# Zero products in TensorE's waits, and the centred residual summed in its own bank

## The diff under test

Three things are done.

1. More zero products: groups that existed grow, and new ones stand ahead of further waits, in the scan's every step and at the ends of the parts.
2. Ahead of four of the norms ("ffn1", "moe1", "causal", "band") the centred residual is no longer made from the finished `xT`. The bank `six[1]` takes `center @ xT` of the old residual, and the products that form the block's output are made a second time into that bank with centred weights (`centered_wo`, prepared on VectorE), or, behind a route, with `center` on `r2`. The norm reads that bank. The `xf` of the rope attention is also summed in its bank, with an identity product on `h`.
3. No barrier stands ahead of a route or of those four norms. The addition to `xT` behind a route goes from GpSimd to VectorE.

```diff
+        def joined(n):
+            nxt = parts[n + 1] if n + 1 < len(parts) else (None, None)
+            return nxt[1] == "route" or (nxt[1] == "norm" and nxt[0] in FOLDED)
...
-        FILL_SOLVE, FILL_MIX, FILL_KEYS = (3, 5), (3, 10, 8, 5), 9
-        FILL_X, FILL_SQUARE, FILL_INVERSE, FILL_SCALE = 0, 2, 3, 2
+        FILL_START = 10
+        FILL_SOLVE, FILL_MIX, FILL_KEYS = (6, 9, 9, 3, 2), (3, 17, 18, 8, 3, 3, 2), 9
+        FILL_FIRST, FILL_STATE = 1, 3
+        FILL_X, FILL_SQUARE, FILL_INVERSE, FILL_SCALE = 0, 3, 5, 4
+        FILL_TAIL, FILL_ROUTE, FILL_ROPE = (3, 3, 3), (3, 4, 5, 7), (3, 4)
...
+        OUT_STEPS = (2, 6, 17)
...
-                eng.drain().then_inc(part_done, 1)
-                eng.wait_ge(part_done, 4 * (n + 1))
+                if not joined(n):
+                    eng.drain().then_inc(part_done, 1)
+                    eng.wait_ge(part_done, 4 * barriers(n))
...
                 def project_out(g):
                     if g == 0:
                         pe.wait_ge(*due("max_done", UNITS))
+                        if kind == "rope":
+                            mm(six[0], ident[:, :], h, stop=False)
+                        else:
+                            mm(six[1], center[:, :], xT[:, :], stop=False)
+                            pe.wait_ge(wo_centered, 1)
                     pe.wait_ge(*due("cn_ready", g + 1))
-                    m = mm(six[0], w[pre + "_wo"][:, g * P:(g + 1) * P], cn[:, g, :], start=(g == 0), stop=(g == G - 1))
+                    if kind != "rope":
+                        m = mm(six[1], centered_wo[pre][:, g, :], cn[:, g, :], start=False, stop=(g == G - 1))
+                        if g == G - 1:
+                            m.then_inc(sig["centered"], 1)
+                    m = mm(six[0], w[pre + "_wo"][:, g * P:(g + 1) * P], cn[:, g, :], start=(g == 0 and kind != "rope"),
+                           stop=(g == G - 1))
...
+                    if u - UNITS in OUT_STEPS:
+                        project_out(OUT_STEPS.index(u - UNITS))
                 weigh_values(G * steps // 2 - 1)
-                for g in range(G - 1):
-                    project_out(g)
                 sum_weights(G - 1)
+                fill(FILL_TAIL[0])
                 spread_sums(G - 1)
+                fill(FILL_TAIL[1])
                 project_out(G - 1)
+                fill(FILL_TAIL[2])
...
                 routed(E_FF - 1)
+                fill(FILL_ROUTE[2])
                 norm_sums(1)
+                mm(six[1], center[:, :], xT[:, :], stop=False)
                 norm_spread(1)
+                fill(FILL_TAIL[1])
+                pe.wait_ge(*due("r2_ready", 1))
+                mm(six[1], center[:, :], r2, start=False).then_inc(sig["centered"], 1)
...
                     for n in range(1, 5):
                         step = 8 * tp + 2 * (n - 1)
+                        fill(FILL_SOLVE[0 if n == 1 else 4], mi)
...
+                    for _ in range(FILL_FIRST):
+                        mm(banks[:, 4, P:L], zeros_b[:, 0:P], zeros_b[:, P:L], start=False, stop=False)
                     pe.wait_ge(*due("u2_ready", i + 1))
                     mm(su, kt_all[r, t, :], u2[r, t % 2, :], start=False, stop=False).then_inc(sig["su_ready"], 1)
+                    for _ in range(FILL_STATE):
+                        mm(banks[:, 0, P:L], zeros_b[:, 0:P], zeros_b[:, P:L])
...
             def route(kind):
+                dve.wait_ge(*due("squared", 1))
+                dve.tensor_copy(xf, six[0]).then_inc(sig["xf_ready"], 1)
                 inverse(NT, cx[:, 0:NT], 1e-6)
```

More of the change, by code:

```diff
@@ L216, in lay_out @@
     return {k: np.ascontiguousarray(v) for k, v in a.items()}
-DELTA_WORDS, WORK_WORDS = 25200, 15632
+DELTA_WORDS, WORK_WORDS = 25200, 15642
 WEIGHT_ORDER = ("ff_", "cb_", "lo_", "cl_", "wi_", "mo_")
@@ L238 @@
         va_ready=1, p_ready=32, cs_ready=4, km_pool=8),
-    "route": dict(var_ready=2, rstd_ready=2, gate_ready=1, mid_ready=4, wT_ps=1, wbc_ready=8, expert_done=8, inverse_step=6,
+    "route": dict(xf_ready=1, var_ready=2, rstd_ready=2, gate_ready=1, mid_ready=4, wT_ps=1, wbc_ready=8, expert_done=8, inverse_step=6,
         inverse_ready=2, fl_ready=1, gate_step=19, w_ready=1, glu_done=4, wT_ready=1, hw_ready=8, y2_ready=1,
@@ L434, in hybrid_network @@
         cl_m, cl_c, cl_o = W.take(H), W.take(2), W.take(1)
+        centered_wo = {"cb": Arena(work, 13100).take(G, P)}
+        wo_mean = Arena(work, 13100 + G * P).take(G)
         W = Arena(work)
@@ L452, in hybrid_network @@
         negtop = W.take(2, 1)
+        centered_wo["wi"] = W.take(G, P)
         W = Arena(work, stage_temps)
@@ L472, in hybrid_network @@
         r2 = W.take(L)
+        assert W.at <= 13100
         loop_names = """centered ln_squared ln_copied ln_var ln_deviation_ready ln_inverse_ready ln_inverse_step inverse_step ln_rstd ln_done squared var_ready deviation_ready inverse_ready rsx_ready rstd_ready rc_step
@@ L480, in hybrid_network @@
             s1_ready max_done mt_ready qa_ready s2_ready p_ready pv_done cs_ready sums_ready rc_ready rinv_ready
-            cn_ready out_ready cl_proj cl_evac cl_step cl_ps cl_act
+            cn_ready out_ready xf_ready cl_proj cl_evac cl_step cl_ps cl_act
             fl_ready gate_ready gate_step gate_act w_ready wT_ps wT_rounded wT_ready mid_ready silu_ready glu_done wbc_ready early_ready
@@ L491, in hybrid_network @@
         sig = loop_sems
-        loaded_norm, loaded_solve, loaded_mix, loaded_late, stored, prepared, prep_act, state_zero, down_loaded, part_done, zeroed, values_clear, masks_rounded, tiles_set = (
+        loaded_norm, loaded_solve, loaded_mix, loaded_late, stored, prepared, prep_act, state_zero, down_loaded, part_done, zeroed, values_clear, masks_rounded, tiles_set, wo_summed, wo_centered = (
             sem(n) for n in ("loaded_norm", "loaded_solve", "loaded_mix", "loaded_late", "stored", "prepared", "prep_act",
                              "state_zero", "down_loaded", "part_done", "zeroed", "values_clear",
-                             "masks_rounded", "tiles_set"))
+                             "masks_rounded", "tiles_set", "wo_summed", "wo_centered"))
         counted = {}
@@ L513, in hybrid_network @@
             elif s[:3] == "ffn":
-                parts += [("rope", "attend"), ("rope", "route")]
+                parts += [("rope", "attend"), (s, "route")]
             elif s[:3] == "moe":
@@ L518, in hybrid_network, with barriers, centered_in @@
                 parts.append((s, "attend"))
+        FOLDED = ("ffn1", "moe1", "causal", "band")
+        def joined(n):
+            nxt = parts[n + 1] if n + 1 < len(parts) else (None, None)
+            return nxt[1] == "route" or (nxt[1] == "norm" and nxt[0] in FOLDED)
+        def barriers(n):
+            return sum(not joined(i) for i in range(n + 1))
+        def centered_in(kind):
+            return six[1] if kind in FOLDED else mi
         MOE_DIFF = 15
@@ L631, in _ @@
                 load(w[k], k, loaded_late)
-            sp.wait_ge(part_done, 4 * (1 + max(n for n, p in enumerate(parts) if p[1] == "route")))
+            sp.wait_ge(part_done, 4 * barriers(parts.index(("band", "norm"))))
             load(mo_down, "mo_down", down_loaded)
-            sp.wait_ge(part_done, 4 * len(parts))
+            sp.wait_ge(part_done, 4 * barriers(len(parts) - 1))
             sp.dma_start(out, xT[:, :]).then_inc(stored, 16)
@@ L665, in norm @@
             def norm(kind):
-                fill(FILL_X)
-                mm(mi[:, :], center[:, :], xT[:, :]).then_inc(sig["centered"], 1)
+                if kind not in FOLDED:
+                    fill(FILL_X)
+                    mm(mi[:, :], center[:, :], xT[:, :]).then_inc(sig["centered"], 1)
                 fill(FILL_SQUARE)
@@ L694, in attend @@
                     mm(six[2][0:64, :], w["ff_wc"], h).then_inc(sig["rope_in"], 1)
+                    fill(FILL_ROPE[0], cx)
                     pe.wait_ge(*due("kvc_done", 1))
@@ L705, in project @@
                     if kind == "rope":
+                        if i == 0:
+                            fill(FILL_ROPE[1], cx)
                         pe.wait_ge(*due("rope_done", key + 1))
@@ L965, in project_out @@
                         pe.wait_ge(*due("diff_ready", 8))
+                        pe.wait_ge(*due("far_step", 16))
+                        mm(six[1], center[:, :], xT[:, :], stop=False)
+                        pe.wait_ge(wo_centered, 2)
                     pe.wait_ge(*due("cn_ready", g + 1))
+                    m = mm(six[1], centered_wo["wi"][:, g, :], wcn[:, g, :], start=False, stop=(g == G - 1))
+                    if g == G - 1:
+                        m.then_inc(sig["centered"], 1)
                     m = mm(banks[:, 0, :], w["wi_wo"][:, g * P:(g + 1) * P], wcn[:, g, :], start=(g == 0), stop=(g == G - 1))
@@ L997, in attend_window @@
                         project_out(n - UNITS_W - 1)
+                fill(FILL_TAIL[1], banks[:, 2, :])
```

(45 more changed lines are left out.)

## The computation

```python
x = L0_attn_a_hidden_states
x = x + _L0_attn_a_ref(_layernorm(x), ...)   # delta rule: solve, scan, mix      "delta"
x = x + _L0_ffn_ref(_layernorm(x), ...)      # rope attention, then routed experts "ffn0"
x = x + _L0_attn_b_ref(_layernorm(x), ...)   # causal attention                  "causal"
x = x + _L0_ffn_ref(_layernorm(x), ...)      # "ffn1"
x = x + _L1_attn_a_ref(_layernorm(x), ...)   # band attention                    "band"
x = x + _L1_ffn_ref(_layernorm(x), ...)      # "moe0"
x = x + _L1_attn_b_ref(_layernorm(x), ...)   # window attention                  "window"
x = x + _L1_ffn_ref(_layernorm(x), ...)      # "moe1"

# the tail of an ffn block:
x1 = _rmsnorm(src + attention(src) @ Wo, norm1_w)      # src is the layer-normed input
out = _rmsnorm(x1 + shared(x1) + routed(x1), norm2_w)
```

## The kernel as it stood

| what | value |
|---|---|
| time, median of 3 runs | 942.34 us (940.28 to 953.14) |
| profiled execution: its own time, and its span on the slowest core | 943.32 us, 941.5 us |
| spans of the 8 cores | 932.2 to 941.5 us |
| mean granted TensorE clock of that core | 0.891 |
| busy: TensorE, VectorE, ScalarE, GpSimd | 89%, 47%, 35%, 11% |
| chain that ended last: TensorE, VectorE, ScalarE, issue | 64%, 12%, 4%, 5% |
| zero products of the `fill` and `stay_warm` kind in one group | 247, 62.0 us, mean 354 ns |

### One profiled run, no edit

The page is one execution under the profiler, slowest core; times in us unless marked ns, Lnnn a source line. Parts: engine busy times, 40 slices in busy tenths (PEclk is TensorE's granted clock), DMA queues, the critical chain, the costliest instruction groups (busy, mean ns, idle before and its releaser), DMA issues.

```text
span 941.5 us, 9898 instructions; the slowest of 8 cores (932.2 to 941.5 us)
## 1 busy us (share of the span) xinstructions
PE 837.7 (89%) x3779; PEld 447.6 (48%) x3779; DVE 446.3 (47%) x883; ACT 327.0 (35%) x497; POOL 100.5 (11%) x119
## 2 busy tenths in 40 slices
PE   5888888978999888998999888999999989789998
PEld 2577844433444434563444343565444445543443
DVE  1165522144983444762688253553433237824322
ACT  1353211212466304443445521543402255424121
POOL 0074500013000002000100000100100033100000
PEclk9877955777999898999899988998899997979999
DMA  7930000000000000000000001100000000000000
GB/s 192 277 119 1 1 1 1 0 1 0 1 1 1 0 1 0 2 1 1 1 0 1 1 1 42 48 1 1 1 0 1 0 1 1 2 0 1 0 1 11
DMA packets 10404, 16.79 MB, mean 18 GB/s; under 512 B 3890, under 2 KB 6964, under 8 KB 9844
## 3 DMA queue, kind: packets, MB, share of 16 engines
q1 hardware_dynamic: 10356, 16.16, 5.8%
HBM read 15.89 MB, written 0.26 MB: 17 GB/s over the span
## 4 chain that ended last, share of the span: by engine, by line
PE 64%; DVE 12%; issue 5%; ACT 4%; POOL 2%; POOLq 0%; ACTq 0%; DVEq 0%; PEldq 0%
PE banks L642 60%; DVE work L1591 5%; ACT work L2014 1%; ACT L2014 1%; PE banks L786 1%; POOL work L2407 1%; PE banks L746 1%; POOL km L2458 1%; ACT sq L2014 1%; PE banks L677 1%; PE banks L792 0%; DVE delta L1921 0%; PE banks L662 0%; POOLq L605 0%; DVE hT L1469 0%
## 5 line engine op out<-in xcount | busy, mean ns | idle before, releaser
L2014 ACT ACTIVATE work<-banks 128x512 f32<-128x512 f32 (+8 forms) x266 | 176.1, 680 | 286.9 <-PE banks L642 280.0
L642 PE MATMUL banks<-work,weights 128*128 128x512 f32 (+3 forms) x440 | 218.2, 625 | 6.2 <-DVE work L1801 2.3
L642 PE MATMUL banks<-delta 128*128 128x128 f32 (+7 forms) x700 | 121.9, 361 | 19.8 <-DVE delta L1921 5.9
L642 PEld LDWEIGHTS banks<-work,weights 128*128 128x128 f32 (+2 forms) x440 | 82.4, 197 | 107.8 <-issue 90.3
L1591 DVE TENSOR_REDUCE work<-banks 128x1 f32<-128x512 f32 (+3 forms) x192 | 113.3, 621 | 28.7 <-PE banks L642 27.5
L642 PEld LDWEIGHTS banks<-delta 128*128 128x128 f32 (+2 forms) x700 | 92.2, 224 | 48.3 <-issue 28.1
L642 PE MATMUL banks<-km,qs 128*128 128x512 f32 (+5 forms) x224 | 95.1, 451 | 7.8 <-DVE work L1591 2.7
L1859 DVE TENSOR_TENSOR work<-work,banks 128x512 f32<-128x512 f32 x64 | 44.0, 688 | 100.5 <-ACT work L2014 76.9
L642 PE MATMUL banks<-hT,weights 128*128 128x512 f32 x156 | 83.0, 644 | 2.8 <-POOLq L605 1.7
L642 PE MATMUL banks<-qa,km 128*128 128x512 f32 (+5 forms) x256 | 72.0, 374 | 0.4
L642 PE MATMUL banks<-work 128*32 128x512 f32 (+8 forms) x778 | 68.7, 412 | 2.7 <-ACT work L2014 2.6
(11 more groups left out here) (259 smaller groups left out, 794.5 us busy)
## 6 DMA issues: line engine op xcount, KB each, us to landing
weights<-in_mo_gate SPq DMA_DIRECT2D x1, 2048.0 KB
weights<-in_mo_up SPq DMA_DIRECT2D x1, 2048.0 KB
weights<-in_mo_down SPq DMA_DIRECT2D x1, 2048.0 KB, 7.7
weights<-in_ff_w SPq DMA_DIRECT2D x1, 1024.0 KB
delta<-in_de_taps SPq DMA_DIRECT2D x1, 768.0 KB, 6.6
delta<-in_levels SPq DMA_DIRECT2D x1, 320.0 KB, 6.2
delta<-in_band_qk SPq DMA_DIRECT2D x1, 320.0 KB
delta<-in_band_kq SPq DMA_DIRECT2D x1, 320.0 KB
```

What stands on the lines that cost most here:

```text
L642: return pe.matmul(o, lhsT, rhs, start=start, stop=stop, skip_group_check=True)
L2014: return act.activation(o, i, fn, **k)
```

## Timing with the edit

Change in run time: +1.1%.

The changed kernel took 962.88 us in the median of 21 runs (949.29 to 1034.86), the kernel before 943.77 us in the median of 21 (939.89 to 1012.03). The ratio is 1.0114 with a 95% interval of 1.0091 to 1.0136, so the change costs some 11 us. The ratio leaves out runs in which a die was disturbed, of which the changed kernel had more; that is why its median stands further off than the ratio says.

What follows compares the result with a forecast made beforehand. TensorE was taken as the bound, busy 89% of the span, with some 205 us at 1.2 GHz. Gains of 6 + 8 + 16 + 10 = 40 us, taken as 36, gave 906 us, range 886 to 926 us.

Steps and rivals of the forecast that it cites:

- That TensorE's clock is worth time: Whole kernel: TensorE, busy 89% of the span, spends about 0.22 of 941.5 us, some 205 us, at 1.2 GHz.
- That the zero products lift the clock in the scan: Scan: added zero products raise the clock from 0.50; 16 steps at about 0.4 us give 6 us.
- The way to the other side: Clock stays low at fills, scan steps lengthen 0.7 us, normalisations overrun: about 957 us; over 2% slower had chance 0.03.
- Zero products in solve and mix: Solve and mix parts: the added zero products were put down as a gain of 8 us.
- The zero products elsewhere: Outside scan, solve and mix: fills remove half of about 80 us at the low clock, gaining about 16 us.
- The fold: Folded residual behind routes and causal attention, and rope attention's dropped addition and barrier: 5 + 2.5 + 3, about 10 us.

## Review

### Why the prediction was wrong

The forecast was 906 us, 36 us faster; the kernel became 1.1% slower. The main cause is the scan: its four zero products per step ran at 1.2 GHz, did not lift the clock, and stood in TensorE's queue ahead of the state product and of the next step. The scan grew from 39.1 to 58.6 us. The prediction had named this way, at about 957 us, and given a kernel slower by over 2% a chance of 0.03. Without those four products and with the rest of the change the kernel took 929.67 us, a ratio of 0.985 to the kernel before; with them alone added to the kernel before it took 961.52 us, 1.0215 of it.

- **That TensorE's clock is worth time** was right. The low clock took 0.22 of the span before and 0.14 after (twice 1 - 0.928). The mix with its norm fell from 50.3 to 55.3 us by core to 46.0 to 46.5 us (49.2 us on one core) in the changed kernel without the scan's zero products; on core 0 the granted clock in it went from 0.68 to 0.91.
- **That the zero products lift the clock in the scan, worth 6 us,** is the step that failed. Its 0.4 us per step came from two state updates, one with a wait of 0.99 us and one with 1.44 us, read as a high and a low clock. Both stood at 0.50; the waits differ because the work of a step changes in groups of four. Where the clock was really lifted, a step with zero products took 2.33 us against 2.64 us without them at the low clock, so 0.3 us: the size was near by luck. What failed outright is that the zero products would raise the clock. In the scan four of 384 columns per step left the granted clock at 0.50 on all steps, although the profile showed TensorE busy for 20.00 of 20 us. The clock had fallen before they could act, just behind the pause between solve and scan: TensorE was busy for 0.09 us of the 1 us from 115 us, and the clock was at 0.60 in the mean of the 1 us from 117 us and at 0.50 from 118 us, when the scan's first zero product had just begun. The kernel before had the same pause and the same fall; that the pause caused it was not tried. With twelve per step it rose to 1.00 within a few steps; with twelve in the first four steps and three in the others it rose and stayed, a step with three took 2.3 us instead of 3.9 to 4.1 us, and the kernel took 923.9 us in its one run. So the zero products were too few to lift a clock that was low at the entry, and enough once it was up. Lifting it had its price: scan and mix together took 87.7 us that way, and 85.2 us with no zero products in the scan at all.
- **The way to the other side** had the mechanism, a clock that stays low and products that lengthen each step, but priced it at 0.7 us per step and 11 us. It measured 1.3 us per step and 19.5 us: the four hold TensorE's queue for 1.50 us per step in the timeline, and only about 0.2 us of that was hidden, as TensorE had only 0.4 us of idle time ahead of a step's first product. Its other half, that the longer groups overrun in every normalisation and cost 14 us, did not happen; they won time.
- **Zero products in solve and mix, 8 us,** was right in sum: with the scan left alone the mix and its norm gave 4 to 9 us by core, 6 in the mean, and the solve 3 us in the mean. On core 0 the solve's clock rose from 0.84 to 0.91 and it took 104.4 us instead of 104.8 us; why a higher clock moved it so little was not tried.
- **The zero products elsewhere, 16 us,** were over-sized. All zero products outside the scan, solve and mix included, are the difference between the changed kernel without the scan's zero products (0.985) and the fold alone (0.9985), about 13 us where 24 had been put down. Behind the delta block the time at 1.2 GHz, summed over windows of 4 us as twice what each lacks of a clock of 1.00, fell from 96 us (80 had been put down) to 41 us, but mainly ffn1 turned it into time, 146.5 to 139.9 us; the window stage kept its dips (31 of the 41 us lie in it and just behind it).
- **The fold, 10 us,** gave 1.4 us by the ratio, with an interval from 0 to 3.1 us (the fold alone measured 940.76 us against 941.76). Behind a route the 2.4 us forecast were there, 2.3 us measured. At the end of the rope attention, from the last output product to the sums of the squares, 0.9 us went (2.68 to 1.81 us) where 1.5 us had been put down. What the sum left out is its price: one centring product and four products with centred weights, each 0.85 us in fp32, in both the causal and the window attention. TensorE was busy for 76 of the causal stage's 82 us without them, so little of them could hide. They are 4.3 us in each attention, against about 0.7 us won at the end, where 1.2 us had been forecast: from the last output products' start to the sums 3.8 us passed before (437.15 to 440.96) and 3.1 us after (451.83 to 454.94). The causal stage as a whole grew by 3.0 us. With the fold kept only behind the routes and no zero products in the scan it fell from 85.1 to 82.6 us, and the kernel took 918.18 us, a ratio of 0.969.

The terms as measured, by ratio: about 20 us (scan's products alone) to 25 us (the scan's products within the change) lost, 13 us won by the other zero products, 1 us by the fold. With the 25 us that leaves the 11 us; the 25 and the 13 us are differences between runs that share the changed kernel, and so they add up by the way they were taken.

The Trainium skill, page "TensorE: Matmul & The Clock Gate", section "What's actually happening", says that the default is the throttled clock and that activity releases the throttle. The trace agrees where twelve zero products per step lifted the clock from 0.50 to 1.00. The scan's window with 20.00 of 20 us busy at 0.50 shows that a profile's busy time does not tell whether the throttle is released. That three per step then hold a clock that is up is by these runs alone.

### What to carry to other kernels

A zero product is free only where TensorE is idle long enough at the clock that it will really have there, so read the granted clock at the entry of a loop and price the filler at that clock, on the chain it stands in. If a loop is entered at the low clock, a few dense steps can lift it and light filling can hold it, so that the same filler no longer costs 1.3 us per step. Compare that with no filler at all before keeping it: here a step at the full clock won 0.3 us, the four dense steps cost 6.9 us, and sixteen steps were too few to earn that back within the scan. When a product is made a second time to save a wait, count the second product at its fp32 price in the place where it stands; an attention that TensorE bounds pays nearly all of it.

### What the runs showed of the hardware

- Busy share and granted clock are not the same thing. At 20.00 of 20 us busy the clock was 0.50 with four zero products of 384 columns per step and 1.00 with thirteen.
- The same instructions can stand at either clock. Four zero products per step left it at 0.50 for 16 steps when it was low on entry, and it stayed at 1.00 for twelve such steps after four denser ones had lifted it, on all eight cores of one run. At the high clock the steps also followed each other 1.7 times as fast, and these runs do not separate the two.
- More filler can cost no more than less. By columns alone thirteen zero products at the low clock are an estimate of 4.2 us per step (13 x 384 / 1.2 GHz); they lifted the clock, and the scan took 59.1 us (58.1 to 62.7 us by core), against 58.6 us with four.
- The mean granted clock of a kernel can rise, here from 0.891 to 0.928, while the kernel becomes slower.
